# The last expert feed-forward computes two chosen experts per batch, with weights copied by register address, and stores in the same stage

## The chip, the core and the metric

One core of a Trainium2 chip runs the whole program. The metric is device time in microseconds (us) for one execution. The core has a tensor engine (TensorE, PE in the profile; its weight loads are listed apart as PEld), a vector engine (DVE), a scalar engine (ACT), GpSimd (POOL) and a queue engine (SP) that only issues transfers. The engines run side by side, each in its own order of instructions, and wait for each other through semaphores. Matmuls write to PSUM, everything else lives in SBUF, with 128 partitions each.

## The reference, cut to what is computed

Two layers of gated cross-attention and feed-forward on x of 32 batches, 56 tokens and 128 channels. The change concerns the last feed-forward alone:

```
pooled = x.mean(axis=1)                                 # one vector per batch
top_scores, top_idx = jax.lax.top_k(pooled @ Wr, 2)     # two of eight experts per batch
weights = jax.nn.softmax(top_scores, axis=-1)
h = gelu(einsum('btd,bkdf->bktf', x, W1[top_idx]) + b1[top_idx])      # 128 -> 512, exact gelu
y = einsum('bktf,bkfd->bktd', h, W2[top_idx]) + b2[top_idx]           # 512 -> 128
out = einsum('bk,bktd->btd', weights, y)
x = x + tanh(g_ffn[1]) * out
```

Every token of a batch goes to the same two experts. All values are float32.

## The kernel before

The program runs in stages, one behind the other, with a barrier of all engines between them: loading, normalisation and cross-attention (first layer), normalisation and self-attention, a mixture of experts, normalisation and cross-attention (second layer), a normalisation (prefix p9_), the last feed-forward (p10_, `expert_ffn_phase`) and the store (p11_, `store_phase`). A tile's name in the profile has the stage's number cut off (p_hs, e_w). `norm_phase` of stage p9_ also issues, on SP, the loads of all weights of the last feed-forward (`expert_ffn_weights`): w1 and w2 of all eight experts stand whole in SBUF, 2 MB each, before it starts.

Data lie with channels on the partitions and the 1792 tokens of all batches along the columns. `expert_ffn_phase` takes the tokens in 4 chunks of 448 (8 batches) and computes all 8 experts for each chunk. `up(n, e)` is four matmuls with a 128x128 block of w1 as the stationary operand and 448 tokens moving (L1227); ACT applies gelu with the bias b1 to each of the four blocks (L1260); `down(n, e)` is four accumulated matmuls (L1234). PE's order is up(e), down(e-1), up(e+1) and so on, so that ACT works on one expert while PE multiplies another. DVE multiplies each expert's result with the batch's routing weight, which is 0 for the six experts that were not chosen (L1297), and adds it up (L1302). Ahead of the chunks, DVE pools the tokens, PE makes the logits, DVE finds the two largest (`top_two`) and spreads the weights over the partitions with one more matmul (L1220). After the last chunk a barrier ends the stage; `store_phase` then adds the gated result to XT on DVE (L1321) and stores four pieces from SP (L1327).

The changed functions, as they are before:

Of the kernel before, what the change touches and what calls it, by code (L numbers as in the profile page):

```python
# [1161 lines left out]
def expert_ffn_phase(nc, res, now, ph):  # L1162
# [4 lines left out]
    XN, UPD = res["XN"], res["UPD"]  # L1167
    tokens, B = res["tokens"], res["B"]
    W, N = chunks_of(tokens)
    BW = W // T  # L1170
    with ExitStack() as ctx:
# [3 lines left out]
        wr, iota, b1, b2, w1, w2 = (now["t"][name] for name in ("wr", "iota", "b1", "b2", "w1", "w2"))  # L1175
        ones = sb("ones", [B, C])
        pooled = sb("pooled", [C, B])
        lg = sb("lg", [B, 1, E])
        best = sb("best", [B, 1, 8])
        where = sb("where", [B, 1, 8], U32)  # L1180
        wheref = sb("wheref", [B, 1, 8])
        one_hot = sb("one_hot", [B, 2, 1, E])
        wt = sb("wt", [B, 4])
        comb = sb("comb", [B, E])
        diag = sb("diag", [B, E, B])
        cw = sb("cw", [C, E, B])
        hs = sb("hs", [C, 2, FB, W])
        part = sb("part", [C, 2, W])
        h_ps = pb("h_ps", [C, FB, 512])
        y_ps = pb("y_ps", [C, 2, 512])  # L1190
        r_ps = pb("r_ps", [C, 512])
        w_dma, NW = now["w_dma"], now["all"]
        route = sem("route")
        pooled_ready = sem("pooled_ready")
        logits_done = sem("logits_done")
        diff_ready = sem("diff_ready")
        exp_ready = sem("exp_ready")
        diag_ready = sem("diag_ready")
        spread = sem("spread")
        cw_ready = sem("cw_ready")  # L1200
        h_done = sem("h_done")
        hs_ready = sem("hs_ready")
        y_done = sem("y_done")
        y_taken = sem("y_taken")
        added = sem("added")
        block = ctx.enter_context(nc.Block())

        def over_chunks(eng, chunk):
            chunk(0, True)
            if N > 1:  # L1210
                with eng.Fori(1, N) as n:
                    chunk(n, False)

        @block.tensor
        def _(pe):
            pe.wait_ge(w_dma, NW)
            pe.wait_ge(pooled_ready, 1)
            pe.matmul(r_ps[0:B, 0:E], pooled[:, :], wr[:, :], start=True, stop=True).then_inc(logits_done, 1)
            pe.wait_ge(diag_ready, 1)
            pe.matmul(r_ps[:, 0:E * B], ones[:, :], diag[:, :, :].rearrange("b e c -> b (e c)"), start=True, stop=True).then_inc(spread, 1)  # L1220

            def up(n, e, first):
                x = XN[:, bass.ds(n * W, W)]
                for f in range(FB):
                    if not (first and e == 0):
                        pe.wait_ge(hs_ready, FB * (E * n + e - 1) + f + 1)
                    pe.matmul(h_ps[:, f, 0:W], w1[:, e, f * C:(f + 1) * C], x, start=True, stop=True).then_inc(h_done, 1)  # L1227

            def down(n, e, first):
                pe.wait_ge(hs_ready, FB * (E * n + e) + FB)  # L1230
                if not (first and e < 2):
                    pe.wait_ge(y_taken, E * n + e - 1)
                for f in range(FB):
                    mm = pe.matmul(y_ps[:, e % 2, 0:W], w2[:, e, f, :], hs[:, e % 2, f, :], start=(f == 0), stop=(f == FB - 1))  # L1234
                mm.then_inc(y_done, 1)

# [12 lines left out]
        def _(act):
            act.wait_ge(diff_ready, 1)  # L1250
            act.activation(wt[:, 0:1], wt[:, 0:1], ACT.Exp).then_inc(exp_ready, 1)
            act.wait_ge(w_dma, NW)

            def chunk(n, first):
                for e in range(E):
                    for f in range(FB):
                        act.wait_ge(h_done, FB * (E * n + e) + f + 1)
                        if f == 0 and not (first and e < 2):
                            act.wait_ge(y_done, E * n + e - 1)
                        act.activation(hs[:, e % 2, f, :], h_ps[:, f, 0:W], ACT.Gelu, bias=b1[:, e, f:f + 1]).then_inc(hs_ready, 1)  # L1260

            over_chunks(act, chunk)

        @block.vector
        def _(dve):
            step = Steps(dve, route)
            step(dve.memset(ones[:, :], 1.0))
            step(dve.memset(wt[:, :], 0.0))
            step(dve.tensor_reduce(pooled[:, :], XN[:, :].rearrange("c (b t) -> c b t", t=T), AX.X, ALU.add))
# [3 lines left out]
            step(dve.tensor_copy(lg[:, 0, :], r_ps[0:B, 0:E]))  # L1273
            top_two(dve, step, lg[:, :, :], best[:, :, :], where[:, :, :], wheref[:, :, :], iota[0:B, :], one_hot[:, :, :, :])
# [512 lines left out]
```

## Time and profile before

| what | us |
|---|---|
| median of 3 runs (2382.36 to 2388.06) | 2383.79 |
| the profiled execution, its own time | 2394.35 |
| its span, first to last instruction | 2392.6 |
| in it: all stages up to the last cross-attention | 2164.0 |
| normalisation p9_ | 18.3 |
| feed-forward p10_ and store p11_ | 210.3 |

The profiled execution is one run, and the profiler's span lies 1.75 us below that run's own time; the span is what the views below divide. The busy time of an engine is the sum of its instructions. A matmul's record reaches beyond the time in which the next one may start, so that for PE the distance between starts counts, not the mean of a record. The clock column is the share of full TensorE speed that was granted (1.00 is 2.4 GHz, 0.50 is 1.2 GHz).

### The profile page before, as it was taken

The numbers are of one execution on the slowest core, as the hardware profiler recorded it, in microseconds if no ns is written. First come the engines' busy times: TensorE is split into PE (matmuls) and PEld (weight loads), VectorE is DVE, ScalarE is ACT, GpSimd is POOL, SyncE is SP. The second block draws the span as 40 slices with busy tenths as digits, with TensorE's granted clock in tenths as the row PEclk, the third lists the DMA queues.
The fourth block names the chain that finished last, engine by engine and source line by source line (L and its number), as shares of the span: only waits on it lengthen the run. The fifth ranks groups of instructions, "written<-read, shape, count | busy, mean of one in ns | idle before, by whom it ended". The sixth has DMA issues, their size and how long they took to land. (4 is left out here: it accounts for less than half of the span.)

```text
span 2392.6 us, 77346 instructions
## 1 busy us (share of the span) xinstructions
PE 2226.8 (93%) x30996; PEld 1563.2 (65%) x30996; DVE 1527.2 (64%) x4479; ACT 1362.7 (57%) x2346; POOL 820.6 (34%) x686
## 2 busy tenths in 40 slices
PE   4899999999999999899868799999999999997998
PEld 2577777777767777678744476776777777664554
DVE  3677677676767767467634677777777777763222
ACT  2566666666666666512321476777777677763443
POOL 4555555555555555035400422322222223210000
PEclk8999999999999999989968899999999999998999
DMA  5666555555555655100000555465464554521000
GB/s 147 153 147 142 139 139 139 139 139 139 145 139 146 143 149 145 37 1 0 0 17 31 117 139 122 105 142 119 112 145 109 124 138 105 131 66 71 1 0 15
DMA packets 86930, 247.46 MB, mean 103 GB/s; under 512 B 17488, under 2 KB 19344, under 8 KB 86288
## 3 DMA queue, kind: packets, MB, share of 16 engines
q1 hardware_dynamic: 78032, 197.35, 34.4%
q10 hardware_dynamic: 8640, 46.08, 7.0%
q8 instruction: 234, 3.83, 0.7%
q14 instruction: 24, 0.20, 0.0%
HBM read 91.92 MB, written 0.92 MB: 39 GB/s over the span
## 5 line engine op out<-in xcount | busy, mean ns | idle before, releaser
L826 DVE CUSTOM_DVE_ANT_0 p_scratch<-p_row_ps,p_maskb 128x500 f32<-128x500 f32 x768 | 502.9, 673 | 257.1 <-issue 246.0
L828 DVE TENSOR_REDUCE p_mxp<-p_row_ps 128x1 f32<-128x500 f32 x768 | 496.5, 673 | 185.3 <-PE p_row_ps L548 183.7
L548 PE MATMUL p_row_ps<-p_kpack,p_qpack 128*128 128x500 bf16 x1536 | 547.9, 381 | 38.2 <-DVE p_mxp L828 14.0
L571 PEld LDWEIGHTS p_sT_ps<-p_qpack,p_kpack 128*128 128x128 bf16 (+1 forms) x6144 | 441.0, 100 | 217.2 <-issue 57.3
L571 PE MATMUL p_sT_ps<-p_qpack,p_kpack 128*128 128x112 bf16 (+1 forms) x6144 | 549.0, 213 | 7.9 <-issue 2.6
L712 ACT ACTIVATE p_pT<-p_sT_ps 128x896 f32<-128x896 f32 x512 | 469.5, 917 | 63.6 <-PE p_sT_ps L571 56.0
L457 POOL TENSOR_TENSOR p_kpart<-p_krest,p_zero 128x500 bf16<-128x500 f32 x192 | 196.7, 1024 | 640.1 <-DVE p_krest L851 639.8
L587 PE MATMUL p_pv_ps<-p_pT,p_vx 128*32 128x112 f32 (+1 forms) x12288 | 405.9, 263 | 8.5 <-issue 7.5
L587 PEld LDWEIGHTS p_pv_ps<-p_pT,p_vx 128*32 128x32 f32 (+1 forms) x12288 | 285.9, 109 | 52.2 <-issue 9.8
L567 PE MATMUL p_sT_ps<-p_pen,identb 128*128 128x448 bf16 (+2 forms) x1024 | 284.3, 306 | 3.2 <-ACT p_qpack L744 1.9
L714 ACT ACTIVATE p_pT<-p_sT_ps 128x448 f32<-128x448 f32 x512 | 279.2, 545 | 0.9 <-PE p_sT_ps L571 0.9
L548 PEld LDWEIGHTS p_row_ps<-p_kpack,p_qpack 128*128 128x128 bf16 x1536 | 134.3, 99 | 156.4 <-issue 74.4
L731 ACT ACTIVATE p_vx<-p_m_ps 128x512 f32<-128x512 f32 x192 | 114.9, 598 | 200.7 <-PE p_m_ps L510 200.7
L459 POOL TENSOR_TENSOR p_kpart<-p_krest,p_kpart 128x500 bf16<-128x500 f32 x192 | 219.0, 1141 | 15.1
L722 ACT ACTIVATE p_kpart<-p_m_ps,x_bias 128x500 bf16<-128x500 f32 x192 | 130.4, 679 | 148.1 <-PE p_m_ps L504 148.1
L510 PEld LDWEIGHTS p_m_ps<-x_wv,x_ctxT 128*128 128x128 f32 (+1 forms) x1536 | 201.0, 190 | 15.2 <-issue 0.3
L504 PE MATMUL p_m_ps<-x_ctxT,x_wk 128*128 128x500 f32 x384 | 199.4, 601 | 8.9 <-DVE p_krest L851 8.8
L510 PE MATMUL p_m_ps<-x_wv,x_ctxT 128*128 128x128 f32 (+1 forms) x1536 | 202.7, 275 | 0.0
L466 POOL TENSOR_SCALAR p_maskb<-p_maskb 128x1500 f32<-128x1500 int32 x32 | 168.3, 5260 | 0.0
L851 DVE SCALAR_TENSOR_TENSOR p_krest<-p_m_ps,x_bias,p_kpart 128x500 f32<-128x500 f32 x192 | 140.3, 731 | 9.5 <-ACT p_kpart L722 9.5
L1260 ACT ACTIVATE p_hs<-p_h_ps,e_b 128x448 f32<-128x448 f32 x128 | 81.3, 636 | 104.7 <-PE p_h_ps L1227 93.9
L567 PEld LDWEIGHTS p_sT_ps<-p_pen,identb 128*128 128x128 bf16 (+1 forms) x1024 | 106.5, 104 | 39.7 <-ACT p_qpack L744 16.6
(208 smaller groups left out, 2484.1 us busy)
## 6 DMA issues: line engine op xcount, KB each, us to landing
p_kpack<-p_kpart SPq DMA_DIRECT2D x768, 187.5 KB, 6.4
x_ctxT<-in_ctxT ACTq DMA_DIRECT2D x60, 750.0 KB, 7.8
p_maskb<-in_mask SPq DMA_DIRECT2D x64, 328.1 KB
p_maskT<-in_maskT SPq DMA_DIRECT2D x32, 336.0 KB, 7.0
e_w<-in_w SPq DMA_DIRECT2D x2, 2048.0 KB, 10.9
x_ctxT<-in_ctxT SPq DMA_DIRECT2D x2, 1500.0 KB, 6.2
p_kpack<-p_ones SPq DMA_DIRECT2D x8, 375.0 KB, 5.9
p_qsel<-in_qsel SPq DMA_DIRECT2D x1, 1536.0 KB, 6.9
```

Source lines behind the costliest of these rows:

```text
L457: pool.tensor_tensor(kpart[:, s, 1, cols], krest[:, u, :], zero[:, 0:1].to_broadcast([C, SW]), ALU.add).then_inc(k1_ready, 1)
L459: pool.tensor_tensor(kpart[:, s, 2, cols], krest[:, u, :], kpart[:, s, 1, cols], ALU.subtract).then_inc(k2_ready, 1)
L504: pe.matmul(m0_ps[:, 0:SW], wk[:, :], ctxT[:, s, u * SW:(u + 1) * SW], start=True, stop=True).then_inc(k_done, 1)
L510: mm = pe.matmul(m1_ps[0:m, jj * C:(jj + 1) * C], ctxT[:, s, j * KC:j * KC + m], wv[:, :], start=True, stop=True)
L548: pe.matmul(row_ps[:, (SB * t + k) % 2, 0:SW], qpack[:, s, t, :, :].rearrange("x h q -> x (h q)"), kpack[:, s, t, k * SW:(k + 1) * SW], st ...
L567: pe.matmul(sT_ps[0:m, k, c0:c0 + len(group) * ROWS].rearrange("x (j h q) -> x j h q", h=2, q=T), res["identb"][:, 0:m], pen[:, s, j0:j0 + ...
L571: mm = pe.matmul(sT_ps[0:m, k, c:c + ROWS].rearrange("x (h q) -> x h q", q=T), kpack[:, s, t, j * KC:j * KC + m], qpack[:, s, t, :, 0:T], ...
L587: mm = pe.matmul(pv_ps[32 * g:32 * g + 32, (t % HALF) * ROWS:(t % HALF + 1) * ROWS], vx[0:m, s, j, t, :], pT[0:m, t % 2, j * ROWS:(j + 1) ...
L712: act.activation(pT[:, t % 2, 0:2 * TB * ROWS].rearrange("p (k w) -> p k w", k=2), sT_ps[:, 0:2, 0:TB * ROWS], ACT.Exp).then_inc(p_ready, 1)
L714: act.activation(pT[:, t % 2, 2 * TB * ROWS:], sT_ps[:, 2, 0:TB * ROWS], ACT.Exp).then_inc(p_ready, 1)
L826: dve.tensor_tensor_reduce(scratch[:, turn, :], bank, maskb[:, s, k * SW:(k + 1) * SW].bitcast(F32), 1.0, -3.0e38, ALU.add, ALU.max, mxp[: ...
L828: dve.tensor_reduce(mxp[:, t, k:k + 1], bank, AX.X, ALU.max).then_inc(s_taken, 1)
```

## The change

The feed-forward runs once per batch, 32 rounds, unrolled, and computes only the two chosen experts. The tokens of a batch, padded from 56 to 64, are now the stationary operand, once in columns 0 to 63 of the array and once in columns 64 to 127, and the chosen weights are the moving operand: in `up(b)` 512 columns of each chosen expert's w1 move, with the two experts on the two halves of the array's columns. The result has tokens of expert 0 on partitions 0 to 63 and of expert 1 on 64 to 127, and 512 hidden values along the columns. The bias b1 comes in by two more matmuls, with the one-hot choice as the stationary operand and b1 split into three bf16 parts (made at the start of the stage by GpSimd, from three small loads) as the moving operand. ACT applies gelu to all 512 columns at once; `turn(b)` transposes the hidden values back in four 128x128 pieces; `down(b)` is eight matmuls, four blocks for each of the two halves; DVE scales by the routing weight times the gate (`take_y`); `join(b)` adds the two halves and turns them back in one matmul; DVE adds that and the b2 part to XT (`take_out`). SP stores four batches at a time as they are done, and `store_phase` goes away.

The moving operand has to stand at an address known to PE, so DVE copies the two chosen w1 (512 columns each) and ACT the two chosen w2 into double buffers. For each copy the engine's sequencer reads the expert's number from SBUF into a register (`value_load`) and uses it in the source address. Some lines of the diff are left out, those of the old functions above all.

```diff
 def expert_ffn_weights(nc, ctx, w, ph):
-    return next_weights(nc, ctx, ph, [("wr", [C, E], w["wr"]), ("iota", [C, E], w["iota1"]), ("b1", [C, E, FB], w["b1"]), ("b2", [C, E], w["b2"]),
+    return next_weights(nc, ctx, ph, [("wr", [C, E], w["wr"]), ("iota", [C, E], w["iota1"]), ("b2", [E, C], w["b2"]),
                                       ("w1", [C, E, F1], w["w1"]), ("w2", [C, E, FB, C], w["w2"])])
...
+        @block.sync
+        def _(sp):
+            sp.wait_ge(b1_zero, 1)
+            for g in range(3):
+                sp.dma_start(b1x[32 * g:32 * g + E, :], w["b1"]).then_inc(b1_dma, 16)
+            for q in range(B // GROUP):
+                cols = slice(q * GROUP * T, (q + 1) * GROUP * T)
+                sp.wait_ge(x_ready, GROUP * (q + 1))
+                sp.dma_start(out[:, cols], XT[:, cols]).then_inc(stored, 16)
+            sp.wait_ge(stored, 16 * (B // GROUP))
+        @block.gpsimd
+        def _(pool):
+            pool.memset(b1x[:, :], 0.0).then_inc(b1_zero, 1)
+            pool.memset(XN[:, tokens:tokens + M - T], 0.0).then_inc(pad_ready, 1)
+            pool.memset(ones[:, :], 1.0).then_inc(pad_ready, 1)
+            pool.wait_ge(b1_zero, 1)
+            pool.wait_ge(pad_ready, 2)
+            pool.tensor_copy(both[0:M, :], res["ident"][0:M, 0:M]).then_inc(both_ready, 1)
+            pool.tensor_copy(both[M:C, :], res["ident"][M:C, M:C]).then_inc(both_ready, 1)
+            pool.wait_ge(both_ready, 2)
+            pool.wait_ge(b1_dma, 48)
+            pool.tensor_copy(b1t[:, :], b1x[:, :]).then_inc(b1_step, 1)
+            pool.wait_ge(b1_step, 1)
+            pool.tensor_tensor(b1x[:, :], b1x[:, :], b1t[:, :], ALU.subtract).then_inc(b1_step, 1)
+            pool.tensor_copy(b1p[0:32, :], b1t[0:32, :]).then_inc(b1_ready, 1)
+            pool.wait_ge(b1_ready, 1)
+            pool.wait_ge(b1_step, 2)
+            pool.tensor_copy(b1u[:, :], b1x[:, :]).then_inc(b1_step, 1)
+            pool.wait_ge(b1_step, 3)
+            pool.tensor_copy(b1p[32:64, :], b1u[32:64, :]).then_inc(b1_ready, 1)
+            pool.wait_ge(b1_ready, 2)
+            pool.tensor_tensor(b1p[64:96, :], b1x[64:96, :], b1u[64:96, :], ALU.subtract).then_inc(b1_ready, 1)
         @block.tensor
         def _(pe):
+            ident = res["ident"]
             pe.wait_ge(w_dma, NW)
             pe.wait_ge(pooled_ready, 1)
...
+            pe.matmul(h_ps[0:B, 0, 0:E], pooled[:, :], wr[:, :], start=True, stop=True).then_inc(logits_done, 1)
+            pe.wait_ge(hot_ready, 1)
+            for g in range(3):
+                for k in range(2):
+                    mm = pe.matmul(h_ps[32 * g:32 * g + 32, 1, k * B:(k + 1) * B], one_hot[:, k, :], ident[0:B, 0:B], start=True, stop=True)
+            mm.then_inc(hot_done, 1)
...
+            def up(b):
+                x = XN[:, b * T:b * T + M]
+                if b == 0:
+                    pe.wait_ge(b1_ready, 3)
+                    pe.wait_ge(chosen_ready, 1)
+                if b == B - 1:
+                    pe.wait_ge(pad_ready, 2)
+                if b >= 2:
+                    pe.wait_ge(hid_ready, b - 1)
+                pe.wait_ge(w1c_ready, 2 * b + 2)
+                for k in range(2):
+                    pe.matmul(h_ps[M * k:M * k + M, b % 2, :], x, w1c[:, b % 2, k, :], start=True, stop=False)
+                for k in range(2):
+                    mm = pe.matmul(h_ps[M * k:M * k + M, b % 2, :], chosen[:, k, b:b + 1].to_broadcast([96, M]), b1p[:, :], start=False, stop=True)
+                mm.then_inc(h_done, 1)
+            def turn(b):
+                pe.wait_ge(hid_ready, b + 1)
+                if b >= 2:
+                    pe.wait_ge(hidT_ready, b - 1)
                 for f in range(FB):
...
+                    mm = pe.transpose(t_ps[:, b % 2, f * C:(f + 1) * C], hid[:, b % 2, f * C:(f + 1) * C], ident[:, :])
+                mm.then_inc(t_done, 1)
+            def down(b):
+                pe.wait_ge(hidT_ready, b + 1)
+                pe.wait_ge(w2c_ready, 2 * b + 2)
+                if b >= 2:
+                    pe.wait_ge(y_ready, 2 * b - 2)
                 for f in range(FB):
+                    for k in range(2):
+                        mm = pe.matmul(y_ps[M * k:M * k + M, b % 2, 0:C], hidT[:, b % 2, f, M * k:M * k + M], w2c[:, b % 2, k, f, :], start=(f == 0), stop=(f == FB - 1))
                 mm.then_inc(y_done, 1)
...
+            def join(b):
+                pe.wait_ge(y_ready, 2 * b + 2)
+                if b >= 2:
+                    pe.wait_ge(x_ready, b - 1)
+                pe.matmul(o_ps[:, b % 2, 0:T], y_sb[:, b % 2, :], both[:, 0:T], start=True, stop=True).then_inc(o_done, 1)
+            for b in range(B + 3):
+                if b < B:
+                    up(b)
+                if b == 0:
+                    pe.wait_ge(pad_ready, 2)
+                    pe.wait_ge(diag_ready, 1)
+                    for k in range(2):
+                        mm = pe.matmul(o_ps[M * k:M * k + M, 0, 0:B], ones[:, :], diag[:, k, :], start=True, stop=True)
+                    mm.then_inc(spread, 1)
+                    pe.wait_ge(comb_ready, 1)
+                    pe.matmul(o_ps[0:E, 1, 0:B], comb[:, :], ident[0:B, 0:B], start=True, stop=True).then_inc(combT_done, 1)
+                if 0 <= b - 1 < B:
+                    turn(b - 1)
+                if 0 <= b - 2 < B:
+                    down(b - 2)
+                if b == 1:
+                    pe.wait_ge(factor_ready, 1)
+                    pe.wait_ge(combT_ready, 1)
+                    pe.matmul(o_ps[:, 0, 0:B], b2[:, :], combT[:, :], start=True, stop=True).then_inc(spread, 1)
+                if b == 3:
+                    pe.wait_ge(offset_ready, 1)
+                    pe.wait_ge(both_ready, 2)
+                if 0 <= b - 3 < B:
+                    join(b - 3)
...
         def _(act):
             act.wait_ge(diff_ready, 1)
             act.activation(wt[:, 0:1], wt[:, 0:1], ACT.Exp).then_inc(exp_ready, 1)
+            def copy_w2(b):
+                if b >= 2:
+                    act.wait_ge(y_done, b - 1)
+                for k in range(2):
+                    e = act.value_load(where[b:b + 1, k:k + 1], min_val=0, max_val=E - 1)
+                    act.activation(w2c[:, b % 2, k, :, :], w2[:, bass.ds(e, 1), :, :].rearrange("x a f c -> x (a f) c"), ACT.Copy).then_inc(w2c_ready, 1)
             act.wait_ge(w_dma, NW)
...
+            act.wait_ge(where_ready, 1)
+            for b in range(B):
+                act.wait_ge(h_done, b + 1)
+                if b >= 2:
+                    act.wait_ge(t_done, b - 1)
+                act.activation(hid[:, b % 2, :], h_ps[:, b % 2, :], ACT.Gelu).then_inc(hid_ready, 1)
+                copy_w2(b)
...
+            def copy_w1(b):
+                if b >= 2:
+                    dve.wait_ge(h_done, b - 1)
+                for k in range(2):
+                    e = dve.value_load(where[b:b + 1, k:k + 1], min_val=0, max_val=E - 1)
+                    dve.tensor_copy(w1c[:, b % 2, k, :], w1[:, bass.ds(e, 1), :].rearrange("c a f -> c (a f)")).then_inc(w1c_ready, 1)
+            step(dve.tensor_copy(wheref[:, :], where[:, :]))
+            step(dve.tensor_tensor(one_hot[:, 0, 0:E], iota[0:B, :], wheref[:, 0:1].to_broadcast([B, E]), ALU.is_equal))
+            dve.tensor_tensor(one_hot[:, 1, 0:E], iota[0:B, :], wheref[:, 1:2].to_broadcast([B, E]), ALU.is_equal).then_inc(hot_ready, 1)
+            dve.tensor_tensor(wt[:, 0:1], best[:, 1:2], best[:, 0:1], ALU.subtract).then_inc(diff_ready, 1)
+            copy_w1(0)
+            dve.wait_ge(hot_done, 1)
+            dve.tensor_copy(chosen[:, :, :], h_ps[0:96, 1, 0:2 * B].rearrange("x (k b) -> x k b", k=2)).then_inc(chosen_ready, 1)
...
+            def take_turned(b):
+                dve.wait_ge(t_done, b + 1)
+                if b >= 2:
+                    dve.wait_ge(y_done, b - 1)
+                dve.tensor_copy(hidT[:, b % 2, :, :], t_ps[:, b % 2, :].rearrange("x (f c) -> x f c", c=C)).then_inc(hidT_ready, 1)
+            def take_offset():
+                dve.wait_ge(spread, 2)
+                dve.tensor_scalar(offset[:, :], o_ps[:, 0, 0:B], gate, None, ALU.mult).then_inc(offset_ready, 1)
+            def take_y(b):
+                dve.wait_ge(y_done, b + 1)
+                if b == 0:
+                    dve.wait_ge(factor_ready, 1)
+                if b >= 2:
+                    dve.wait_ge(o_done, b - 1)
+                for r in (slice(0, T), slice(M, M + T)):
+                    dve.tensor_scalar(y_sb[r, b % 2, :], y_ps[r, b % 2, 0:C], factor[r, b:b + 1], None, ALU.mult).then_inc(y_ready, 1)
+            def take_out(b):
+                cols = slice(b * T, (b + 1) * T)
+                dve.wait_ge(o_done, b + 1)
+                if b == 0:
+                    dve.wait_ge(offset_ready, 1)
+                dve.scalar_tensor_tensor(XT[:, cols], o_ps[:, b % 2, 0:T], offset[:, b:b + 1], XT[:, cols], ALU.add, ALU.add).then_inc(x_ready, 1)
+            copy_w1(1)
+            for b in range(B + 2):
+                if b + 2 < B:
+                    copy_w1(b + 2)
+                if b < B:
+                    take_turned(b)
+                if b == 0:
+                    take_offset()
+                if 0 <= b - 1 < B:
+                    take_y(b - 1)
+                if 0 <= b - 2 < B:
+                    take_out(b - 2)
...
-        for name, shape in (("XT", [C, tokens]), ("XN", [C, tokens]), ("UPD", [C, tokens]), ("HN", [C, tokens]), ("gates", [C, 4]), ("avg", [C, C]), ("eps", [C, 1]),
+        for name, shape in (("XT", [C, tokens]), ("XN", [C, tokens + 8]), ("UPD", [C, tokens]), ("HN", [C, tokens]), ("gates", [C, 4]), ("avg", [C, C]), ("eps", [C, 1]),
...
-            expert_ffn_phase(nc, res, now, "p10_")
-        store_phase(nc, res, gate(3), out, "p11_")
+            expert_ffn_phase(nc, res, now, aps, gate(3), out, "p10_")
...
-    o["b1"] = c(f("b1").reshape(E, FB, C).transpose(2, 0, 1))
-    o["b2"] = c(f("b2").T)
+    o["b1"] = f("b1")
+    o["b2"] = f("b2")
```

## Rows read from the trace of the kernel before

**Rows 1.** Windows by stage: length, busy (instructions) of each engine, then PE clock, DMA.
```profile
2182.30:2189.80 7.50, 1.40 (x5) 0.69 (x5) 4.86 (x18) 1.49 (x2) 0.00 (x0) 0.57 0.00 0
2189.80:2200.00 10.20, 10.20 (x23) 5.07 (x23) 0.42 (x1) 6.26 (x9) 0.00 (x0) 0.81 0.00 0
2200.00:2387.10 187.10, 184.36 (x491) 92.91 (x489) 39.36 (x60) 76.37 (x120) 0.00 (x0) 1.00 0.00 0
2387.10:2392.60 5.50, 0.00 (x0) 0.00 (x0) 2.47 (x4) 0.00 (x0) 0.00 (x0) 0.60 0.46 168
```

**Rows 2.** Groups by line and shape, last two stages: busy us, mean ns, idle before, releaser.
```profile
L1234 PE MATMUL p_y_ps<-p_hs,e_w 128*128 128x448 f32 x256 | 101.3, 539 | 0.0
L1260 ACT ACTIVATE p_hs<-p_h_ps,e_b 128x448 f32<-128x448 f32 x128 | 81.3, 636 | 104.7 <-PE p_h_ps L1227 93.9
...
L1297 DVE SCALAR_TENSOR_TENSOR p_part<-p_y_ps,e_b,p_cw 128x448 f32<-128x448 f32 x28 | 19.1, 683 | 128.9 <-PE p_y_ps L1234 128.9
```

**Rows 3.** Timeline, PE in the feed-forward: start us, us, what (several merged as xN).
```profile
2200.79 2.42 PE L1227 MATMUL p_h_ps<-XN,e_w 128*128 128x448 f32 x6
```

**Rows 4.** Timeline, weight loads of the self-attention (64-column tiles in L1493).
```profile
1158.74 0.10 PEld L1490 LDWEIGHTS p_s_ps<-p_causalb,identb 128*128 128x128 bf16 x1
1159.03 0.78 PEld L1493 LDWEIGHTS p_s_ps<-p_kblk,p_qp 128*64 128x64 f32 x16 [0.20 <-issue]
1159.95 0.52 PEld L1511 LDWEIGHTS p_u_ps<-p_uT,p_wout 128*128 128x128 f32 x4
1160.39 0.97 PEld L1501 LDWEIGHTS p_proj_ps<-HN,a_wcos 128*128 128x128 f32 x8
1161.29 0.97 PEld L1501 LDWEIGHTS p_proj_ps<-HN,a_wsin 128*128 128x128 f32 x8
...
1162.95 0.91 PEld L1536 LDWEIGHTS p_s_ps<-ident,p_s_sb 128*112 128x112 f32 x8
1163.84 0.30 PEld L1501 LDWEIGHTS p_proj_ps<-HN,a_wcos 128*128 128x128 f32 x2
```

**Rows 5.** Groups by line and shape, DVE, whole span.
```profile
L893 DVE TENSOR_SCALAR UPD<-p_sT_ps,x_bias 128x448 f32<-128x448 f32 x6 | 4.1, 684 | 3.9 <-PE p_sT_ps L677 3.8
L237 DVE CAST qsel<-p_qsel 128x3072 bf16<-128x3072 f32 x1 | 1.8, 1760 | 10.0 <-DMA gather<-in_gather 10.0
L1284 DVE COPY p_cw<-p_r_ps 128x256 f32<-128x256 f32 x1 | 0.4, 424 | 1.3 <-PE p_r_ps L1220 1.3
L238 DVE CAST identb<-ident 128x128 bf16<-128x128 f32 x1 | 0.2, 221 | 0.0
```

**Rows 6.** Groups by line and shape, ACT, whole span.
```profile
L173 ACT ACTIVATE p_sq<-p_dev 128x448 f32<-128x448 f32 x16 | 9.2, 578 | 30.6 <-DVE p_dev L200 30.6
```

**Rows 7.** DMA issues by line: count, KB, median us to landing; last three stages.
```profile
outT<-XT SPq DMA_DIRECT2D x4, 224.0 KB, 2.1
...
e_b<-in_b SPq DMA_DIRECT2D x1, 16.0 KB, 2.0
```

**Rows 8.** Timeline, SP issuing loads.
```profile
2164.72 0.43 SPq L97 DMA_DIRECT2D e_iota<-in_iota  x1
```

**Rows 9.** Groups by line and shape, GpSimd, whole span.
```profile
L457 POOL TENSOR_TENSOR p_kpart<-p_krest,p_zero 128x500 bf16<-128x500 f32 x192 | 196.7, 1024 | 640.1 <-DVE p_krest L851 639.8
...
L1101 POOL COPY p_comb_wide<-p_comb 112x576 f32<-112x576 f32 x8 | 4.9, 666 | 32.8 <-DVE p_comb L1136 32.8
...
L1442 POOL MEMSET p_kblk<- 128x448 f32 x1 | 0.5, 517 | 0.0
```

**Rows 10.** Timeline, start of the feed-forward stage and the end of the program.
```profile
2182.45 0.17 DVE L1267 MEMSET p_ones<- 32x128 f32 x1 [0.84 <-PEq L78]
...
2186.72 0.15 DVE L1275 TENSOR_TENSOR p_wt<-p_best 32x1 f32<-32x1 f32 x1
...
2387.14 2.47 DVE L1321 SCALAR_TENSOR_TENSOR XT<-UPD,gates,XT 128x448 f32<-128x448 f32 x4 [1.20 <-PEq L78]
```

**Rows 11.** Windows at the end of the last cross-attention; columns as in rows 1.
```profile
2150.00:2160.00 10.00, 7.91 (x200) 6.08 (x200) 0.08 (x1) 6.67 (x12) 0.00 (x0) 1.00 0.01 2
```

More of the change, by code:

```diff
@@ L1157, in expert_ffn_weights, with expert_ffn_phase @@
 def expert_ffn_weights(nc, ctx, w, ph):
-    return next_weights(nc, ctx, ph, [("wr", [C, E], w["wr"]), ("iota", [C, E], w["iota1"]), ("b1", [C, E, FB], w["b1"]), ("b2", [C, E], w["b2"]),
+    return next_weights(nc, ctx, ph, [("wr", [C, E], w["wr"]), ("iota", [C, E], w["iota1"]), ("b2", [E, C], w["b2"]),
                                       ("w1", [C, E, F1], w["w1"]), ("w2", [C, E, FB, C], w["w2"])])
-def expert_ffn_phase(nc, res, now, ph):
-    XN, UPD = res["XN"], res["UPD"]
+def expert_ffn_phase(nc, res, now, w, gate, out, ph):
+    XT, XN = res["XT"], res["XN"]
     tokens, B = res["tokens"], res["B"]
-    W, N = chunks_of(tokens)
-    BW = W // T
+    M = 64
+    GROUP = 4
     with ExitStack() as ctx:
@@ L1203, in expert_ffn_phase @@
+        t_done = sem("t_done")
+        hidT_ready = sem("hidT_ready")
         y_done = sem("y_done")
-        y_taken = sem("y_taken")
-        added = sem("added")
+        y_ready = sem("y_ready")
+        o_done = sem("o_done")
+        x_ready = sem("x_ready")
+        stored = sem("stored")
         block = ctx.enter_context(nc.Block())
[L1208 to L1212, printed above, removed]
+        @block.sync
@@ L1245, in _ @@
-            over_chunks(pe, chunk)
-            down(N - 1, E - 1, False)
+            def join(b):
[27 more added lines that the diff above has]
+                    join(b - 3)
@@ L1266, in _ @@
             step = Steps(dve, route)
-            step(dve.memset(ones[:, :], 1.0))
+            step(dve.memset(one_hot[:, :, :], 0.0))
             step(dve.memset(wt[:, :], 0.0))
-            step(dve.tensor_reduce(pooled[:, :], XN[:, :].rearrange("c (b t) -> c b t", t=T), AX.X, ALU.add))
+            step(dve.memset(y_sb[:, :, :], 0.0))
+            step(dve.tensor_reduce(pooled[:, :], XN[:, 0:tokens].rearrange("c (b t) -> c b t", t=T), AX.X, ALU.add))
             dve.tensor_scalar(pooled[:, :], pooled[:, :], 1.0 / T, None, ALU.mult).then_inc(pooled_ready, 1)
@@ L1283, in _ @@
+            dve.wait_ge(hot_ready, 1)
+            step(dve.tensor_scalar(comb[:, :], one_hot[:, 0, 0:E], wt[:, 2:3], None, ALU.mult))
+            dve.scalar_tensor_tensor(comb[:, :], one_hot[:, 1, 0:E], wt[:, 3:4], comb[:, :], ALU.mult, ALU.add).then_inc(comb_ready, 1)
             dve.wait_ge(spread, 1)
[L1284 to L1302 removed]
@@ L1304, in _ @@
-            over_chunks(dve, chunk)
-def store_phase(nc, res, gate, out, ph):
-    XT, UPD = res["XT"], res["UPD"]
-    W, N = chunks_of(res["tokens"])
-    with ExitStack() as ctx:
-        sem = phase_semaphores(nc, ctx, ph)
-        x_ready = sem("x_ready")
-        stored = sem("stored")
-        block = ctx.enter_context(nc.Block())
-        @block.vector
-        def _(dve):
-            for n in range(N):
-                cols = slice(n * W, (n + 1) * W)
-                dve.scalar_tensor_tensor(XT[:, cols], UPD[:, cols], gate, XT[:, cols], ALU.mult, ALU.add).then_inc(x_ready, 1)
-        @block.sync
-        def _(sp):
-            for n in range(N):
-                sp.wait_ge(x_ready, n + 1)
-                sp.dma_start(out[:, n * W:(n + 1) * W], XT[:, n * W:(n + 1) * W]).then_inc(stored, 16)
-            sp.wait_ge(stored, 16 * N)
+            dve.tensor_scalar(factor[:, :], o_ps[:, 0, 0:B], gate, None, ALU.mult).then_inc(factor_ready, 1)
```

117 lines of the change are left out of this document (50 added, 67 removed).

## The prediction

> **What bounds the kernel now.** Read the windows by stage first. From 2200.0 to 2387.1 us PE is busy 184 of 187 us at a granted clock of 1.00, ACT 76, DVE 39, and the transfers rest [rows 1]. The groups by line say who waits: gelu stood 104.7 us idle, mostly for the up matmuls, and the scaling of the result 128.9 us for the down matmuls [rows 2]. So PE sets the pace. A float32 matmul is two passes through the array: L1234 has 256 records for 128 matmuls [rows 2]. The pitch of a pass comes from the timeline, where six passes of 448 columns last 2.42 us; less the last record of 0.54 that is 1.88 over five, or 0.375 us [rows 2, 3]. An expert for a chunk is 16 passes, 6.0 us; 32 of them make 192 us, which is the stage. Before it lie 7.5 us of routing and a slow first stretch (clock 0.57, then 0.81), behind it 5.5 us of residual and store [rows 1]. What any change here is worth is therefore read on PE until another engine needs more per batch.
>
> **What the change removes.** The 32 steps of 6.0 us, the barrier ahead of the store and the four residuals of 2.47 us [rows 10].
>
> **What it adds: PE per batch.** A pass costs 0.375/448 = 0.84 ns per column. Whether two 64-column tiles run at once is the question that halves or doubles the sum, and the self-attention answers it: 16 passes of 112 columns (1.50 us one by one) have their weight loads within 0.78 us, and the next kind starts 0.92 us after the first [rows 4]. So pairs do overlap: 0.75 us of stream and 0.17 us to go back to the whole array. Going the other way, a bf16 matmul of 448 columns is followed by the tiles after 0.29 us [rows 4]; I put 0.19 to its stream (half a float32 pass) and 0.10 to the change of width.
> - up: two experts x two passes x 512 columns = 4 x 0.43, two at once: 0.86 us; the bias, two bf16 matmuls of 512 columns at once: 0.21.
> - turn: eight transposes take 0.89 us from their first load to the next kind's [rows 4], 0.11 each; four: 0.45.
> - down: 16 passes of 128 columns, 0.107 each, two at once: 0.86.
> - join: two passes behind a 128-column weight load, by L1501 (eight in 0.90 us [rows 4]) 0.11 each: 0.22.
> - four changes of width per batch: 2 x (0.10 + 0.17) = 0.54.
>
> Sum 3.14 us. Two of eight experts are a quarter of the work, yet PE needs over half as much, because 56 tokens fill less than a block, the transposes and the join are new, and the width keeps changing.
>
> The Trainium skill ("TensorEngine Tiling", Key Properties) says that a change of the tiling mode, not of the tile alone, drains the engine; this speaks against the change, and the rows show such a loss. If each of four drains cost the whole tail of a record (0.54 - 0.375 = 0.165 us), the batch would need 3.26 us and the end would come 3.5 us later.
>
> **DVE per batch.** The two w1 copies, SBUF to SBUF, 512 columns of float32: the casts of 3072 and 128 columns (1760 and 221 ns) give 0.52 ns per column beside 154 ns that no column costs, so 0.42 us a copy. From PSUM the copy of 256 columns took 424 ns, which less 154 is 1.05 per column [rows 5]; at that rate a w1 copy would be 0.69. I take 0.42, since those casts also read float32 from SBUF. The hidden copy from PSUM, 512 columns: 0.69. Two scalings of 128 columns with a pointer scalar, from the 684 of L893: 684 - 320 x 1.05 = 0.35 each. The residual of 56 columns: 684 - 392 x 1.05 = 0.27. With six gaps of some 0.05: 2.8 us (3.3 with slow copies). **ACT per batch:** gelu of 512 columns 0.69 (L1260 scaled up by 64 columns [rows 2]), two copies of 0.65 (L173 scaled [rows 6]): 2.0 us. Both stay under PE.
>
> **The register loads.** Each copy has its expert number read from SBUF by the sequencer of the engine, two per batch on DVE and on ACT, each with a check of its bounds and an address sum. No row of before shows one. Below it may cost next to nothing; above, the nearest is a load of 16 KB through a queue, 2.0 us to landing [rows 7]; nearer in kind, an instruction that a sequencer carries out itself, is SP's issue of a transfer, 0.43 us [rows 8]. I take 0.43 plus as much for check and address, 0.9 us. I assume that a sequencer takes the next load while its engine still works, so that the second load lies under the first copy, and the first under the residual before it; what is queued behind a load is the rest of DVE's round, and PE's down and join wait for that. The loads begin to set the pace when two of them and some 0.6 us of handing on nine instructions exceed PE's 3.14, that is above 1.25 us each. At 2.0 us the batch takes 2 x 2.0 + 0.1 to 0.6, say 4.1 to 4.6.
>
> I add 0.15 us per batch for releases that reach the next engine late, and take 3.3 us.
>
> **The start.** The stage begins at 2182.4 [rows 10]. The first up waits for GpSimd's three parts of b1: a memset 0.5, three issues of 0.43 on SP, 2.0 to landing [rows 7 to 9], then four copies and two subtractions at 0.67 to 1.02 (COPY and L457 [rows 9]), 4.0 to 6.2, and 0.6 of waits between them: 2190.8 to 2193; I take 2192.5. DVE's routing is shorter: its last step fell at 2186.7 [rows 10], two copies with their loads and some memsets behind it make 2189.5 or so. Before, the first up came at 2189.8. At the low clock [rows 1] up(0) takes 2.1. Then the weights must be spread, in a matmul that stands behind up(0), before DVE's in-order stream reaches the copies for up(1): about 2197. up(1) and turn(0), still slow, bring up(2) to 2200. From there 29 rounds to up(31).
>
> **The end.** After up(31) starts, nothing hides: up 1.2, gelu 0.8, turn 1.0 (PE still has other batches' pieces), copy 0.8, take_y(30) 0.7, down 1.0, scalings 0.8, join 0.4, residual 0.4 and the waits between, 7.8 in all; then the last store. Before, the last residual ended at 2389.6 and the program at 2392.6 [rows 1, 10], so 3.0 for that: 10.8. The earlier stores and the copies that now go to SP meet an idle queue. If b1 and the store were not so covered, each would cost its 2 us once.
>
> **Sum.** 2200 + 29 x 3.3 + 10.8 = 2306.5 against 2392.6: 86 us less. The profiled execution ran 2394.35, so it would be 2308; the median lies 10.6 lower and I carry the difference over: 2383.8 - 86.1 = 2298.
>
> **Rivals.**
> - *The register loads set the pace* (1.25 to 2.0 us each). For it: nothing shows their price, and four sit in each round. Against: an SP issue is 0.43. Rounds of 3.4 to 4.4: 2300 to 2330.
> - *The two column halves run one after the other* (512 moving columns where the rows show 112): up 1.71 + 0.43, down 1.71, a round of 5.06, 2200 + 147 + 10.8 = 2358, median scale 2349. Against it: L1493.
> - *The clock falls*, since PE now waits in every round: at half speed a round is 6.3, the end 2393.5, no change. Against it: a window with PE busy 79% still had 1.00 [rows 11]; a PE at half clock would also be busy throughout, and the same rows show a busy PE rising from 0.81 to 1.00 [rows 1].
> - *Slower:* a register load of more than 2.8 us. The break-even round is (2392.6 - 2210.8)/29 = 6.27; DVE's sequencer fills it with two loads and 0.6 of handing on from 2.8 us each. That would be above even the queue's landing of 2.0, so it needs a path to memory that no row shows. At 3.2 us: a round of 7.0, 2404 on the median's scale.
> - That the change does not do what it says I see no room for: the number of passes per batch is written out.
>
> **Chances.** Forecast 0.66, loads at the pace 0.17, halves in turn 0.08, clock 0.04, slow loads 0.05. The forecast's own range: 2.8 us a round (changes of width for nothing, DVE at its sum) gives 2283; 3.5 with a start 3 us later, 2307. The range reaches into the first rival: 2281 to 2330. A change of 0.3%, 7 us, is about what a measurement of this kernel can tell from none. Faster 0.92 (the first three, and half the fourth), same 0.03, slower 0.05.
>
> **What would show it.** In the profile after: up rounds 3.3 us apart, four passes of up within 0.9 us of loads, PE's clock at 1.00 after 2200, DVE's w1 copies at 0.42 us, up(0) near 2192 behind GpSimd's last subtraction, the last store some 3 us before the end. I am wrong if DVE or ACT stand idle ahead of the copies with "issue" as the reason (the loads), if the passes of up start 0.43 us apart (no overlap), or if GpSimd's work on b1 takes over 10 us.

## The result

The changed kernel took 2297.39 us (median of 4 runs, 2296.70 to 2298.52), the kernel before 2385.93 in 4 runs beside it: a ratio of 0.9629 with a 95% interval of 0.9611 to 0.9647. The forecast was 2298, inside 2281 to 2330.

The profiled execution of the changed kernel took 2297.3 us with a span of 2295.5. Its stage begins with ACT's first table load at 2173.26 and ends with the span, 122.2 us later; before, the same distance was 2392.6 - 2182.37 = 210.2. So the stage gave back 88.0 us, where the sum had said 86.1. The other 9 us by which the two spans differ lie ahead of the stage, whose work the change leaves as it was but for one small load. Between the profiles below, the stage begins anywhere from 2169 to 2182, so the experiments are read by the length of the stage and the distance between rounds, and by their medians only where those agree.

The windows by stage come first (length, then busy us and count of PE, PEld, DVE, ACT, POOL, then PE's clock and the transfers): routing, the first three rounds, the rounds at full pace, and what follows the last up.

```profile
2173.20:2181.70 8.50, 0.69 (x14) 0.52 (x15) 6.80 (x18) 1.49 (x2) 5.86 (x11) 0.56 0.02 6
2181.70:2195.20 13.50, 11.48 (x50) 4.99 (x52) 5.33 (x16) 5.37 (x8) 0.00 (x0) 0.52 0.00 1
2195.20:2284.70 89.50, 89.50 (x790) 52.74 (x786) 67.89 (x168) 48.90 (x84) 0.00 (x0) 1.00 0.03 10
2284.70:2295.50 10.80, 6.92 (x71) 4.83 (x70) 5.24 (x15) 3.01 (x5) 0.00 (x0) 0.92 0.06 21
```

In the third row PE is busy for all of its 89.5 us at a clock of 1.00, as it was in [rows 1]; DVE and ACT have become much busier and still wait. One round in the timeline (weight loads of PE, then DVE):

```profile
2233.57 0.20 PEld L1298 LDWEIGHTS p_h_ps<-p_w1c,XN 128*64 128x64 f32 x4
...
2234.06 0.12 PEld L1300 LDWEIGHTS p_h_ps<-p_b1p,p_chosen 96*64 96x64 bf16 x2 [0.29 <-issue]
...
2234.43 0.43 DVE L1393 COPY p_w1c<-e_w 128x512 f32 x1
...
2234.80 0.42 PEld L1308 LDWEIGHTS p_t_ps<-ident,p_hid 128*128 128x128 f32 x4 [0.63 <-issue]
...
2235.19 0.43 DVE L1393 COPY p_w1c<-e_w 128x512 f32 x1 [0.33 <-issue]
...
2235.39 0.85 PEld L1318 LDWEIGHTS p_y_ps<-p_w2c,p_hidT 128*64 128x64 f32 x16 [0.17 <-issue]
...
2236.41 0.30 PEld L1325 LDWEIGHTS p_o_ps<-p_both,p_y_sb 128*128 128x128 f32 x2 [0.17 <-issue]
...
2236.77 0.14 PEld L1298 LDWEIGHTS p_h_ps<-p_w1c,XN 128*64 128x64 f32 x2
```

From load to load: up and bias 1.23 us, turn 0.59, down 1.02, join 0.36, in all 3.20. Between the 26 rounds from 2201.62 to 2284.70 the mean is 3.195. The two DVE copies start 0.76 apart, 0.43 of it work and 0.33 "issue": that is the part of the register load that the first copy does not cover, and nobody on PE waits for it. The groups of this stage (busy us, mean ns, idle before) say the same:

```profile
L1362 ACT ACTIVATE p_w2c<-e_w 128x512 f32 x64 | 40.2, 630 | 44.4 <-PE p_y_ps L1318 43.3 <-issue 0.3
L1298 PE MATMUL p_h_ps<-p_w1c,XN 128*64 128x512 f32 x128 | 37.2, 661 | 4.5 <-DVE p_chosen L1401 2.5 <-DVE p_w1c L1393 2.0
L1318 PE MATMUL p_y_ps<-p_w2c,p_hidT 128*64 128x128 f32 x512 | 35.4, 281 | 0.0
L1393 DVE COPY p_w1c<-e_w 128x512 f32 x64 | 28.1, 440 | 15.2 <-issue 13.9
...
L1419 DVE COPY p_hidT<-p_t_ps 128x512 f32<-128x512 f32 x32 | 21.9, 685 | 4.6 <-PE p_t_ps L1308 4.6
```

PE's up waited 4.5 us in the whole stage, and all of it ahead of the first two batches.

### The profile page after: what moved, and what is told of

It is laid out like the page before. It is cut to its first block and busy times, and to the rows that moved or that the text cites. A ratio compares the mean times of both kernels' runs of the same rounds, so it can differ in the third digit from the quotient of the medians.

```text
span 2295.5 us, 78599 instructions
## 1 busy us (share of the span) xinstructions
PE 2137.1 (93%) x31398; PEld 1526.3 (66%) x31398; DVE 1565.9 (68%) x4611; ACT 1335.0 (58%) x2314; POOL 827.5 (36%) x697
## 5 line engine op out<-in xcount | busy, mean ns | idle before, releaser
L744 ACT ACTIVATE p_qpack<-p_m_ps 2x224 bf16<-2x224 f32 x256 | 88.9, 347 | 40.8 <-PE p_m_ps L536 37.4
```

## The experiments

Each kernel is the changed one with one edit, unless said otherwise; line numbers shift a little with the edits. The stage runs from its first ACT table load to the span's end, in the one execution that was profiled; the round is the mean distance of the later up loads. The kernel before was timed anew beside each group of runs: its median was 2388.5 beside e1 to e4, 2390.7 beside e5, e11 and e12 and some 2398 beside e7 to e10, so ratios of different groups can differ by up to half a per cent for that reason alone.

```
kernel              stage    round   median us  ratio to before, 95%
changed             122.2    3.195   2297.39    0.9629 [0.9611, 0.9647]
e1_fixed_experts    120.5    3.196   2297.65    0.9614 [0.9594, 0.9635]
e2_two_loads_each   128.6    3.372   2302.99    0.9639 [0.9620, 0.9659]
e3_halves_in_turn   137.7    3.682   2313.54    0.9688 [0.9668, 0.9708]
e5_one_half         150.0    4.062   2324.77    0.9729 [0.9690, 0.9767]
e4_two_changes      113.6    2.853   2287.79    0.9576 [0.9557, 0.9594]
e11_no_bias         115.6    2.978   2288.33    0.9563 [0.9528, 0.9597]
e12_store_at_end    125.7    3.196   2302.68    0.9625 [0.9592, 0.9659]
e7_b1_early         118.9    3.195   2294.79    0.9565 [0.9541, 0.9588]
e8_early_w1         118.0    3.195   2293.12    0.9560 [0.9542, 0.9579]
e9_all_three        107.5    2.853   2279.71    0.9519 [0.9497, 0.9541]
e10_kept_busy       106.5    2.853   2279.23    0.9507 [0.9483, 0.9531]
```

**e1_fixed_experts: are the register loads hidden?**

```
-  e = dve.value_load(where[b:b + 1, k:k + 1], min_val=0, max_val=E - 1)
-  dve.tensor_copy(w1c[:, b % 2, k, :], w1[:, bass.ds(e, 1), :]...)
+  dve.tensor_copy(w1c[:, b % 2, k, :], w1[:, k:k + 1, :]...)
   (and the same on ACT for w2)
```

> The copies take experts 0 and 1 for every batch, from fixed addresses, so no register load is left on DVE or ACT; what is copied is then not what the routing chose. Theory (PE sets the pace, the loads are hidden behind the engines' other work): the round stays at 3.19 us, and only the two first copies, which are on the way to up(0) and up(1), gain: 0 to 2 us of the whole, 2295.5 to 2297.5. Rival (each load's 0.75 us pitch holds releases back, so that part of the 3.19 is lateness): the round falls to about 3.05, 5 us or more of the whole, 2292 or less.

The round is 3.196, the same to a nanosecond or two; the stage is 1.8 us shorter, all at the start (up(1) comes 3.9 us after up(0), not 5.0, and the clock came back to 1.00 sooner by 3.0 us). The loads cost nothing in the rounds, and no part of the 3.195 is a release that they hold back.

**e2_two_loads_each: how far from the edge?**

```
+  dve.value_load(where[b:b + 1, k:k + 1], min_val=0, max_val=E - 1)
   e = dve.value_load(where[b:b + 1, k:k + 1], min_val=0, max_val=E - 1)
```

> DVE reads each expert number twice before the copy, four loads in a round in place of two; ACT as it is. Theory (a load costs DVE's sequencer about 0.75 us, one after the other, while the engine works on what was handed over): four loads 3.0 us and 0.6 of handing on, a round of 3.6 (3.4 to 4.0) in place of 3.19, DVE's copies behind an idle time that ends with issue: 2309 (2303 to 2321). Rival 1 (the visible 0.75 is not the load; a second one costs nearly nothing): the round stays at 3.19, 2297. Rival 2 (the sequencer does not run ahead of its engine): the round is the 2.55 us of work plus 2.2 to 3.0 of loads, 4.8 to 5.5 us, 2345 to 2365.

The round rose to 3.372, just under the range of the theory, and PE now does wait:

```profile
2215.60 0.43 DVE L1394 COPY p_w1c<-e_w 128x512 f32 x1 [0.22 <-issue]
2217.32 0.43 DVE L1394 COPY p_w1c<-e_w 128x512 f32 x1 [1.30 <-issue]
...
2231.21 1.08 PE L1298 MATMUL p_h_ps<-p_w1c,XN 128*64 128x512 f32 x4 [0.16 <-DVE p_w1c L1394]
```

The two copies of a batch start 1.35 us apart on the mean of 24 rounds (1.15 to 1.72) in place of 0.76. So one more load, with its bounds check, adds 0.59 us on the mean, not the 0.75 that I had put on it; what makes up the other 0.17 of the 0.76 was not tried.
**e3_halves_in_turn and e5_one_half: do two 64-column tiles run at once?**

```
e3  - for f in range(FB):
    -     for k in range(2):
    + for k in range(2):
    +     for f in range(FB):
e5  as e3, and both experts into one half:
    - mm = pe.matmul(y_ps[M * k:M * k + M, b % 2, 0:C], ...)
    + mm = pe.matmul(y_ps[0:M, b % 2, k * C:k * C + C], ...)
```

> The down matmuls run all of the first expert, then all of the second, so that passes next to each other use the same half of the columns. Theory (two 64-column tiles run at once where they alternate): down takes 1.71 us in place of 0.86, the round 4.05 in place of 3.19, about 30 rounds: 2323 (2318 to 2327). Rival (the order plays no part, a pass of 128 columns costs the same beside its neighbour): 2297.

> The down matmuls of both experts write the same half of the columns (the second expert's result goes beside the first's, and both are scaled with the first expert's factor, so the output differs), one expert after the other. Theory (only tiles in different halves run at once): 16 passes of 0.107 us one by one, down's loads over 1.6 us and 1.8 to the next kind in place of 1.03, the round 4.05 in place of 3.19: the stage 26 us longer, 2323 (2320 to 2327). Rival (the order of the passes decides, not the half, as in the kernel with the experts in turn): a round of 3.68, 2313. Rival 2 (a pass of 128 columns is cheaper than 0.107 us when it stands alone): less than 3.68.

Down's weight loads in the timeline, first of e3, then of e5:

```profile
2231.92 1.34 PEld L1318 LDWEIGHTS p_y_ps<-p_w2c,p_hidT 128*64 128x64 f32 x16 [0.17 <-issue]
```

```profile
2234.83 1.72 PEld L1318 LDWEIGHTS p_y_ps<-p_w2c,p_hidT 128*64 128x64 f32 x16 [0.17 <-issue]
```

With both experts in one half the round is 4.062, 0.867 more than 3.195: the passes run one by one (loads over 1.72 us), and the overlap in the changed kernel (0.85) is complete. With the halves kept and only the order changed, it is 0.487 more, not the 0.86 that was expected: the loads are 0.11 us apart inside a half, but 0.055 apart around the step from the first expert to the second. There the passes of both halves run together, which saved 0.38 us. My theory was too simple: the half decides whether passes can overlap at all, the order how much of it comes about.

**e4_two_changes: what do the changes of width cost?** (The conditions on b are left out.)

```
 for b in range(B + 3):
     up(b)
-    turn(b - 1)
     down(b - 2)
+    turn(b - 1)
     join(b - 3)
```

> In each round down stands ahead of turn, so up, bias and down (half the columns) and then turn and join (all of them) follow each other: two changes of width in place of four. Theory (a pair of changes costs 0.27 us, as in the prediction): the round falls from 3.19 to 2.93, 30 rounds: 8 us less, 2289 (2287 to 2291); DVE, with 2.55 us of work and one visible load wait of 0.33, comes near to its own pace. Rival 1 (changes cost nothing, what seems to be a change is the tail of the matmuls): the round stays, 2297. Rival 2 (the skill's drain: 0.165 each): 0.33 less, a round of 2.9 at DVE's pace, 2288.

```profile
2232.17 0.69 DVE L1419 COPY p_hidT<-p_t_ps 128x512 f32<-128x512 f32 x1 [0.55 <-PE p_t_ps L1308]
2232.22 0.20 PEld L1298 LDWEIGHTS p_h_ps<-p_w1c,XN 128*64 128x64 f32 x4
...
2232.70 0.12 PEld L1300 LDWEIGHTS p_h_ps<-p_b1p,p_chosen 96*64 96x64 bf16 x2 [0.29 <-issue]
...
2233.13 1.02 PEld L1318 LDWEIGHTS p_y_ps<-p_w2c,p_hidT 128*64 128x64 f32 x16 [0.31 <-DVE p_hidT L1419]
...
2233.56 0.60 ACT L1370 ACTIVATE p_hid<-p_h_ps 128x512 f32<-128x512 f32 x1
...
2234.32 0.42 PEld L1308 LDWEIGHTS p_t_ps<-ident,p_hid 128*128 128x128 f32 x4 [0.17 <-ACT p_hid L1370]
...
2234.71 0.30 PEld L1325 LDWEIGHTS p_o_ps<-p_both,p_y_sb 128*128 128x128 f32 x2
```

The round fell by 0.342 us, so a change costs 0.171, on the mean of one each way. Where the width stays the same, less is lost: from turn to join the 0.17 ahead of the load is gone, and from bias to down the load waits 0.31, where bias to turn had 0.63. DVE and ACT do not set this pace, though the lines name them: the hidden copy had ended 0.27 us before down's load and gelu 0.16 before turn's, and DVE itself waited 0.55 us for PE. So the new round is again PE's sum. The rule of the Trainium skill ("TensorEngine Tiling (Array Packing)", Key Properties), that a change of tiling mode drains the engine, is what this shows, and the tail of a record (0.165) was the better price for it than my mean of 0.135.

**e11_no_bias**

```
-  for k in range(2):
-      mm = pe.matmul(h_ps[M * k:M * k + M, b % 2, :], chosen[...], b1p[:, :], start=False, stop=True)
   (and the matmuls of up then end the sum)
```

> The two bfloat16 matmuls that add b1 are left out of every batch, so the hidden values miss their bias; b1 is still prepared, and up(0) still waits for it. Theory (PE's round is the sum of its streams, and this one is 0.21): a round of 2.98 in place of 3.19, the stage 7 us shorter, 2290 (2288 to 2292). Rival 1 (the bias passes run beside the last passes of up): 3.19, 2297. Rival 2 (DVE, with two loads and 2.55 us of work, takes over as the bound): a round between 2.98 and 3.19.

The round is 2.978, 0.217 less. The term was 0.21.

**e12_store_at_end**

```
-  sp.wait_ge(x_ready, GROUP * (q + 1))
+  sp.wait_ge(x_ready, B)
```

> All eight stores of the output wait for the last batch, so none runs under the matmuls of later batches. Theory (the stores of the change are covered until the last; behind it eight issues of 0.33 to 0.43 us and one landing follow each other): the end is 2.3 to 3.0 us later, 2300. Rival 1 (the stores cost nothing wherever they stand, the end is set by one landing): 2297. Rival 2 (the 896 KB at once take as long as the store stage did before, and more): 5 us later, 2302.

```profile
2295.96 0.28 DVE L1439 SCALAR_TENSOR_TENSOR XT<-p_o_ps,p_offset,XT 128x56 f32<-128x56 f32 x1 [0.21 <-PE p_o_ps L1325]
2296.26 3.82 SPq L1249 DMA_DIRECT2D outT<-XT  x8
```

The end comes 14.27 us after the last up in place of 10.80: 3.5 us more, over the theory's 2.3 to 3.0, because the eight issues took 3.82 us, 0.48 each, with 2.7 us from the last issue to the end as in the changed kernel. The rounds are untouched. This is what the stores under the rounds are worth.

**e7_b1_early: what holds up(0)?** GpSimd's work on b1 and its three loads move into the normalization stage:

```
 def load_next(block, nxt):
 ...
+        if "b1_sp" in nxt:
+            nxt["b1_sp"](sp)
 ...
 def norm_phase(nc, res, src_gate, want_rms, ph, nxt):
 ...
             pool.memset(ones[:, :], 1.0).then_inc(ones_ready, 1)
+            if "b1_pool" in nxt:
+                nxt["b1_pool"](pool)
```

> The three parts of b1 are made by GpSimd (and loaded by SP) in the normalization stage that runs before the expert stage, not inside it. Theory (in the changed kernel DVE's small steps of the routing and its first two w1 copies stand still until GpSimd's running instruction ends, as their ends fall together): without GpSimd in the stage, the cast of the indices falls from 0.66 to about 0.16 us, the first one-hot from 0.51 to 0.16, the two w1 copies from 0.54 and 1.07 to 0.43, and up(0) starts 6.7 us after the stage's first ACT table load in place of 8.4: 1.7 us less, 2295.7. Rival (these DVE steps are slow for another reason, a cold start of the stage): up(0) stays at 8.4 behind DVE, 2297.4. If the normalization is slowed by GpSimd in its turn, its own steps show it, and the gain is eaten there.

The routing of the changed kernel, GpSimd and DVE together:

```profile
2176.84 1.15 POOL L1265 TENSOR_TENSOR p_b1x<-p_b1x,p_b1t 96x512 f32<-96x512 f32 x1
...
2177.17 0.15 DVE L1385 FIND_INDEX8 p_where<-p_best,p_lg 32x8 uint32<-32x8 f32 x1
2177.36 0.66 DVE L1395 CAST p_wheref<-p_where 32x8 f32<-32x8 uint32 x1
2177.94 0.60 POOL L1266 COPY p_b1p<-p_b1t 32x512 bf16<-32x512 bf16 x1
2178.05 0.51 DVE L1396 TENSOR_TENSOR p_one_hot<-e_iota,p_wheref 32x8 f32<-32x8 f32 x1
...
2179.98 1.21 POOL L1273 TENSOR_TENSOR p_b1p<-p_b1x,p_b1u 32x512 bf16<-32x512 f32 x1
2180.40 1.07 DVE L1393 COPY p_w1c<-e_w 128x512 f32 x1 [0.22 <-issue]
```

and the same DVE steps with b1 made early:

```profile
2185.68 0.16 DVE L1401 CAST p_wheref<-p_where 32x8 f32<-32x8 uint32 x1
2185.88 0.15 DVE L1402 TENSOR_TENSOR p_one_hot<-e_iota,p_wheref 32x8 f32<-32x8 f32 x1
...
2187.88 0.43 DVE L1399 COPY p_w1c<-e_w 128x512 f32 x1 [0.33 <-issue]
```

The cast ends at 2178.02, the subtraction on GpSimd at 2177.99; the one-hot at 2178.56, the copy on GpSimd at 2178.54. Without GpSimd they take 0.16 and 0.15 us. Not every step is held: the search for the index (FIND_INDEX8) took 0.15 under the same subtraction. up(0) starts 6.9 us into the stage in place of 8.4. The stage is 3.3 us shorter, twice what was expected, and the rest is the clock: up(2)'s round ran at 1.00 and took 2.6 us in place of 4.6 (next experiment). The normalization did not pay for it: DVE's steps there took 0.62 us each beside GpSimd as they did without, and that stage's length in the three kernels with b1 early, 16.4 to 18.9 us from its first DVE step, is about what the others show too (16.2 to 18.8).

**e8_early_w1**

```
+  copy_w1(1)
   dve.wait_ge(spread, 1)
   dve.tensor_scalar(factor[:, :], ...)
 ...
-  copy_w1(1)
   for b in range(B + 2):
```

> DVE's two w1 copies for the second batch stand ahead of its wait for the spread of the routing weights, not behind it. Theory (PE's 2.0 us ahead of up(1) is that order and nothing else): up(1) starts 3.0 us after up(0) in place of 5.0, and all that follows comes 2 us earlier: 2295.4. Rival (the granted clock rises at the same moment however the work stands, so that what is done at 0.50 grows): half of it, 1 us, 2296.4.

up(1) starts 2.9 us after up(0) in place of 5.0, as expected, but the stage is 4.2 us shorter. The mean clock from 5 to 25 us after the stage's start was 0.59 in the changed kernel and 0.59 or 0.60 in the four with the same start (e3, e4, e5, e12), 0.74 in e7, 0.76 here and 0.84 with all three edits: it came back to 1.00 at 21.5 us into the stage in the changed kernel, and at 15.2, 14.7 and 11.4 us in these. So in these three the earlier work also had the clock back earlier; the rival had it the wrong way round. The gap ahead of up(1) does not explain it alone: it was 2.0 us in the changed kernel and in e7 too, and in e2 it was 3.25 us, with the clock back at 21.5 all the same. What sets the moment was not tried by itself, and each kernel has one profiled execution.

**e9_all_three and e10_kept_busy**

```
e10 = e9 and, in the routing,
+  def keep_busy(n):
+      for _ in range(n):
+          pe.matmul(t_ps[:, 1, 0:C], ident[:, :], ident[:, :], start=True, stop=True)
```

> Down ahead of turn in the round, b1 made early and the second batch's w1 copies early, together. Theory (the three are independent): a round of 2.85 us in place of 3.19, and 1.7 and 2.0 us less at the start: 9.6 + 3.7 less than the changed kernel, 2284 (2282 to 2287). Rival (with shorter waits ahead of it, the first stretch at the low clock lasts longer in work, or DVE's own 2.5 us of a round begins to hold PE): 2287 to 2289.

> As e9_all_three, and PE runs 24 float32 matmuls of 128 columns on the identity, whose result nobody reads, in the stretches of the routing in which it would stand idle (10 ahead of the pooled sums, 6 behind the logits, 8 behind the one-hots). Theory (the granted clock fell to 0.50 in the routing because PE stood idle, and stays there until PE has worked for a while): the clock stays at or comes back to 1.00 before up(0), the first three rounds need half, 4 to 5 us less than e9_all_three: 2280. Rival (so short a stretch does not bring it back, and the added matmuls, at the low clock, stand in the way of the routing): 0 to 3 us more than e9_all_three.

The three edits nearly add up: 2279.71, faster than both kernels. Its ratio of 0.9519 cannot be set beside the changed kernel's 0.9629, since the kernel before took some 12 us longer in this group; the gain is read from the stage. That is 14.7 us shorter than the changed one's: 8.7 for the order (e4), 3.3 and 4.2 for the start make 16.2. The missing 1.5 us would fit the clock, which e7 and e8 each gave back to the same round; this was not tried. The added matmuls did keep the clock at 1.00 through the routing and the first rounds, but the stage fell by only 1.0 us, not 4 to 5, and the medians don't tell the two apart. At full clock PE waits for others there:

```profile
2180.59 1.08 PE L1312 MATMUL p_h_ps<-p_w1c,XN 128*64 128x512 f32 x4 [0.93 <-DVE p_w1c L1407]
...
2181.82 0.42 PEld L1322 LDWEIGHTS p_t_ps<-ident,p_hid 128*128 128x128 f32 x4 [0.63 <-ACT p_hid L1384]
```

## Why the prediction was right

- **What bounds the kernel.** PE before and after. e11, e4 and e5 each changed PE's passes, and the round followed to within 0.02 us of the stream or tail that was taken out or put in; e1 took work from DVE's and ACT's sequencers, and the round did not move.
- **PE per batch.** The large streams were right: bias 0.217 against 0.21 (e11), the overlap of the halves 0.867 against 0.86 (e5). Three errors partly cancel. The changes of width were put too low, 0.54 for four where e4 makes it 0.68. The streams, by the loads of a round less 0.171 for each change, come to 2.51 against 2.60, mostly turn (0.42 against 0.45) and join (0.19 against 0.22). So nothing of the round is left over for the 0.15 of late releases, and e1 shows none from the loads. That left 3.3 against 3.195, about 3 us over 29 rounds.
- **DVE and ACT.** The copies were priced well: w1 0.43 (0.42), hidden 0.685 (0.69), scaling 0.35 (0.35), residual 0.275 (0.27). Gelu and a w2 copy took 0.58 and 0.63 (0.69 and 0.65).
- **The register loads.** 0.76 with check and address, against 0.9 taken, and free as argued, though not hidden quite as described: the first copy takes 0.43, and DVE stands idle for the other 0.33 until the second copy. By its letter this is the first sign of being wrong that the prediction named (DVE idle ahead of the copies with "issue", 13.9 us in the stage). The sign was badly chosen, because DVE's idle time cost nothing while PE was the bound (e1). The edge of 1.25 us was tested from the other side: at 1.35 DVE sets the pace (e2), where the same rule, two loads and 0.6, gives 3.30 and 3.372 was measured.
- **The start** came out right by two errors. up(2) was put 17.6 us into the stage and came at 17.35. But up(0) came at 8.4, not 10.1: GpSimd's chain was shorter, and DVE's routing, which I had thought done earlier, ended with it, because GpSimd held it up. On the other side the clock was still at 0.50 when up(2) began, so the two rounds from up(2) took 4.6 and 3.3 us, 1.4 more than two full rounds, where I had counted full rounds from there.
- **The end** was 10.8, as predicted: 7.7 for the last batches and 3.1 for the last store (7.8 and 3.0).
- **The sum.** The stage was put at 124.1 us and took 122.2: 0.25 less up to up(2), 3.0 less for the rounds, 1.4 more for the two slow ones. The mechanism was right; that the forecast of 2298 lies within 1 us of the measured median is luck: the medians lie 88.5 apart, not 86.1, and the kernel before took 2.1 us more beside the changed one than in the runs that the forecast started from.
- **The rivals.** Loads at the pace: not in this kernel, though one more load per copy brings it. Halves in turn: refuted by e5, which shows what down alone would have cost. Falling clock: 1.00 from up(3) to the last up, though it came back later than I had put it. Slow loads: 0.59 us, far from 2.8. Two sums were a little off: by its own rule (4.6 us a round at 2.0 us a load) the first rival reached 2335, not 2330, and the chances listed for "faster" add up to 0.93, not 0.92.

## What to carry to other kernels

Count PE's passes at the width they will have: the two chosen experts of 64 columns together cost little more than one as long as both halves of the array are fed. When a round mixes tile widths, put the steps of one width next to each other; that alone was worth 9 us here. Reading addresses into registers is cheap as long as two loads and the engine's handing on fit under the bounding engine's round, and it is worth working out how far the edge is, which was one load away. That the moving operand needs a copy at a fixed address at all is how this kernel is made; no run tried to let PE read the expert's number itself.

## What the runs showed of the hardware

Some of DVE's SBUF steps stood still until GpSimd's running instruction ended: a 32x8 cast took 0.66 us beside it and 0.16 without, a 32x8 comparison (the one-hot) 0.51 and 0.15, a w1 copy 1.07 and 0.43. The Trainium skill ("SBUF — State Buffer", Who interferes with whom) says that such DVE operations and GpSimd take the shared ports for a whole instruction; the equal ends of the cast and the comparison agree. Passes of 64-column tiles overlapped fully when they alternated between the halves of the array, in part when one half's came after the other's (e3: 0.49 us more a round), and not at all in one half (e5: 0.87 more). A change between the two widths cost 0.17 us (e4). And the granted clock, at 0.50 since the routing, came back to 1.00 at 21.5 us into the stage in the changed kernel, at 14.7 without the gap of 2.0 us ahead of up(1) (e8), but also at 15.2 with that gap and an earlier up(0) (e7); why stays open.
